# An interaction network for recommendation: the last tile's sum on TensorE, the scores as a column, two sums moved

**Trace summary.** One profiled execution on the slowest core, in us unless ns is written; L12 is line 12 of the kernel. 1 busy time (PEld: TensorE's weight loads), 2 busy tenths in 40 slices (PEclk: granted clock), 3 DMA queues, 4 the chain that ended last, 5 costly groups with the idle time before them and its releaser, 6 DMA issues.

```text
span 321.2 us, 5070 instructions; the slowest of 8 cores (318.0 to 321.2 us)
## 1 busy us (share of the span) xinstructions
PE 307.2 (96%) x1334; PEld 231.5 (72%) x1334; DVE 266.7 (83%) x652; ACT 255.7 (80%) x926; POOL 226.1 (70%) x223
## 2 busy tenths in 40 slices
PE   8968999999999999999999999999999999999997
PEld 3646878676776866677777677777777777897874
DVE  3549979889799899789878997889968997968972
ACT  1249888795987996988989888998899988957861
POOL 6557788988888889987988798785545455314570
DMA  6543231414202912500250025003300000000000
GB/s 165 147 150 73 48 75 16 102 30 90 54 4 66 257 49 74 113 2 5 39 147 2 5 45 142 4 4 89 93 0 3 1 0 2 0 0 3 1 0 0
DMA packets 14001, 16.89 MB, mean 53 GB/s; under 512 B 3622, under 2 KB 10046, under 8 KB 13845
## 3 DMA queue, kind: packets, MB, share of 16 engines
q1 hardware_dynamic: 11125, 15.89, 18.0%
q0 software_dynamic: 2848, 0.68, 3.0%
HBM read 15.31 MB, written 1.24 MB: 52 GB/s over the span
## 4 chain that ended last, share of the span: by engine, by line
PE 52%; ACT 21%; DVE 15%; issue 8%; DMA 2%; SPq 1%; DVEq 0%; ACTq 0%
PE ps L888 14%; PE ps L892 12%; PE ps L889 12%; ACT ps L578 10%; PE ps L790 9%; ACT lanes L578 8%; DVE lanes L703 5%; DVE lanes L698 4%; DVE pair L610 2%; DMA w2x<-w 2%; DVE w2l L657 2%; PE ps L835 1%; ACT x1h L510 1%; ACT x1f L511 1%; PE ps L853 1%
## 5 line engine op out<-in xcount | busy, mean ns | idle before, releaser
L888 PE MATMUL ps<-w2h,x1h 128*128 128x512 f32 (+1 forms) x320 | 143.6, 449 | 6.2 <-DVE lanes L698 3.9
L578 ACT ACTIVATE ps<-ps,x 128x128 f32<-128x128 f32 x484 | 134.0, 395 | 15.3 <-PE ps L892 13.7
L892 PE MATMUL ps<-w2h,x1l 128*128 128x512 f32 (+1 forms) x320 | 124.3, 389 | 1.6 <-issue 1.3
L889 PE MATMUL ps<-w2l,x1h 128*128 128x512 f32 (+1 forms) x320 | 123.5, 386 | 0.0
L703 DVE SCALAR_TENSOR_TENSOR lanes<-ps,x,lanes 128x128 f32<-128x128 f32 x412 | 115.0, 339 | 9.9 <-PE ps L892 5.5
L423 POOL DMA_INDIRECT emb<-table,rows x89 | 98.1, 1102 | 26.7 <-issue 11.8
L578 ACT ACTIVATE lanes<-ps,x 128x128 f32<-128x128 f32 x352 | 102.9, 426 | 16.1 <-PE ps L892 13.9
L698 DVE TENSOR_TENSOR lanes<-ps,lanes 128x512 f32<-128x512 f32 x121 | 81.8, 680 | 17.6 <-ACT ps L578 13.5
L453 POOL TENSOR_TENSOR lanes<-lanes 128x512 f32<-128x512 f32 (+2 forms) x93 | 82.6, 888 | 8.8 <-DVE lanes L698 2.5
L888 PEld LDWEIGHTS ps<-w2h,x1h 128*128 128x128 f32 x320 | 60.2, 188 | 31.8 <-DVE lanes L698 10.2
L443 POOL TENSOR_TENSOR lanes<-lanes 128x512 f32<-128x512 f32 x32 | 43.2, 1351 | 48.4 <-DVE lanes L698 32.0
(11 more groups left out here) (55 smaller groups left out, 121.0 us busy)
## 6 DMA issues: line engine op xcount, KB each, us to landing
fac<-fields SPq DMA_DIRECT2D x25, 234.0 KB
fac<-fields SPq DMA_DIRECT2D x10, 175.5 KB
w2x<-w SPq DMA_DIRECT2D x3, 512.0 KB
emb<-table,rows POOLq DMA_INDIRECT x89
mlps<-mlp SPq DMA_DIRECT2D x1, 1410.0 KB, 9.0
fac<-fields SPq DMA_DIRECT2D x10, 117.0 KB
fields<-emb SPq DMA_DIRECT2D x15, 53.6 KB
w2x<-w SPq DMA_DIRECT2D x1, 580.5 KB
```

What stands on the lines that cost most here:

```text
L578: scale = act.activation(to[:, at], bank[:, at], ACT.Copy, scale=x0[:, t, m:m + 1])
L888: pe.matmul(dst, hi, w2h[:, w], start=True, stop=False)
L889: pe.matmul(dst, hi, w2l[:, w], start=False, stop=False)
L892: pe.matmul(dst, lo, w2h[:, w], start=False, stop=True).then_inc(bank_full, 1)
```

**Timings so far.**

| what | value |
|---|---|
| time, median of 3 runs | 322.54 us (321.33 to 323.26) |
| profiled execution: its own time / span of its slowest core | 323.05 / 321.2 us |
| spans of the 8 cores | 318.0 to 321.2 us |
| granted TensorE clock, mean of a core | 1.0 (0.995 on one core) |
| TensorE busy | 307.2 us (96%) |
| VectorE busy | 266.7 us (83%) |
| ScalarE busy | 255.7 us (80%) |
| GpSimd busy | 226.1 us (70%) |
| VectorE tensor_reduce of the last tile | 312.85 to 314.11 us |
| span's end behind the issue of the last store (319.70 us) | 1.5 us |

**Reference program.**

```python
def _cin_layer(x0, xk, W, b):
    out = jnp.einsum('bhd,bmd,shm->bsd', xk, x0, W) + b[None, :, None]
    return jax.nn.relu(out)
e = jnp.stack([tbl_0[ids[:, 0]], ..., tbl_38[ids[:, 38]]], axis=1)   # (2048, 39, 16)
x1 = _cin_layer(e, e, W1, b1)      # (2048, 128, 16)
x2 = _cin_layer(e, x1, W2, b2)     # (2048, 128, 16)
z = jnp.concatenate([x1.sum(axis=-1), x2.sum(axis=-1)], axis=-1)
h = jnp.concatenate([z, dense_ctx], axis=1)
h = jnp.maximum(h @ W_top1 + b_top1, 0.0)     # 272 -> 512
h = jnp.maximum(h @ W_top2 + b_top2, 0.0)     # 512 -> 256
y = h @ W_top3                                # 256 -> 1
```

**Change tried.** Five parts. (1) In the last matmul the activations are the weights and the 256 weights of the last layer move, so the 128 scores come as a column over 128 partitions; the copy is 128x1 and the store writes 4 bytes from each partition. (2) `sum_x1` of the chunks from the sixth on moves on VectorE from the chunk's first tile (bank 8) to its fourth (bank 1). (3) `sum_x2` is done for two tiles in a row, one of them a tile later than before. (4) In the last tile bank 7 is scaled by ScalarE into a free lane and no longer added by VectorE, GpSimd folds the second lane once instead of twice, the VectorE reduce is gone, and TensorE adds ten blocks of 128x128 by matmuls with the identity into one bank: four of bank 7, four of lane one, two of lane two. ScalarE's ReLU reads that bank. (5) Three matmuls that kept TensorE occupied in this wait are gone; one fourth of the first MLP layer's early part runs between the ReLU and the sum, one fourth behind the sum.

```diff
-LAST = Kind({0: 0, 2: 1, SHORT: 2}, (3, 4, 7),
-            ((1, 1, 0), (4, 3, 1), (5, 5, 0), (6, 4, 1), (8, 8, 0), (9, 7, 0), (9, 9, 0)), 4)
+LAST = Kind({0: 0, 2: 1, SHORT: 2}, (3, 4), ((1, 1, 0), (4, 3, 1), (5, 5, 0), (6, 4, 1), (8, 8, 0)), 2, (7,), (9,))
...
-    plan("sum_x1", TILE0[q], 8, q)
+    plan("sum_x1", TILE0[q] + (3 if q >= WHOLE else 0), 1 if q >= WHOLE else 8, q)
...
-    at = (t + 3, 3)
+    at = (t + 3 + (t + 1) % 2, 3)
...
-                sp.dma_start(out[at, :].rearrange("n a -> a n"), y[:, at]).then_inc(y_out, 16)
+                sp.dma_start(out[at, :], y[:, k:k + 1]).then_inc(y_out, 16)
...
-                        elif step < KIND[t - 1].steps - 1:
+                        elif step < KIND[t - 1].steps:
                             fold_two(t - 1, step)
...
-                act.copy(y[:, k * MR:(k + 1) * MR], ps[0:1, Y_BANK[k], N2 * MR:(N2 + 1) * MR]).then_inc(y_set, 1)
+                act.copy(y[:, k:k + 1], ps[0:MR, Y_BANK[k], N2 * MR:N2 * MR + 1]).then_inc(y_set, 1)
...
-            def sum_last(t):
-
-                rest = lanes[:, t % SETS, :, :].rearrange("p l n -> p (l n)")[:, 0:LANE + S]
+            def add_own(t, n):
+
+                to = lanes[:, t % SETS, 0, :]
                 dve.wait_ge(added, ADDED0[t + 1])
-                dve.wait_ge(tree, STEPS0[t] + KIND[t].steps - 1)
-                wait(dve, x2_set, t - SETS + 1)
-                dve.tensor_reduce(x2s[:, t % SETS, :], rest.rearrange("p (b s) -> p s b", s=S), AX.X, ALU.add).then_inc(tree, 1)
+                dve.wait_ge(bank_full, t * NB + n + 1)
+                for b in range(BLOCKS[n]):
+                    at, m = slice(b * S, (b + 1) * S), FIELD0[n] + b
+                    dve.scalar_tensor_tensor(out=to[:, at], in0=bank_at(t, n)[:, at], scalar=x0[:, t, m:m + 1],
+                                             in1=to[:, at], op0=ALU.mult, op1=ALU.add).then_inc(last_added, 1)
...
-                    mm = pe.matmul(ps[0:1, Y_BANK[k], N2 * MR:(N2 + 1) * MR], wt3s[:, j:j + 1], h2[:, j, :], start=(j == 0),
+                    mm = pe.matmul(ps[0:MR, Y_BANK[k], N2 * MR:N2 * MR + 1], h2[:, j, :], wt3s[:, j:j + 1], start=(j == 0),
                                    stop=(j == N2 - 1))
...
+            def add_block(lane, b, start=False, stop=False):
+
+                return pe.matmul(ps[:, SUM_BANK, 0:S], ident[:, :], lane[:, b * S:(b + 1) * S], start=start, stop=stop)
+
+            t = NT - 1
+            one, two, apart = lanes[:, t % SETS, 0, :], lanes[:, t % SETS, 1, :], lanes[:, (t + 1) % SETS, 0, :]
+            wait_consumed(NT * NB - RING + 1)
+            pe.wait_ge(scaled, scaled_by(t, LAST.apart[0]))
+            for b in range(BANK):
+                add_block(apart, b, start=(b == 0))
+            *others, last = due("sum_x2", NT, 0)
+            for i, turns in others:
+                sum_x2(i, turns)
+            for b in range(BANK // 2):
+                pe.wait_ge(last_added, b + 1)
+                add_block(one, b)
+            pe.wait_ge(tree, STEPS0[t + 1])
+            for b in range(BANK >> (LAST.steps - 1)):
+                add_block(two, b)
+            for b in range(BANK // 2, BANK):
+                pe.wait_ge(last_added, b + 1)
+                mm = add_block(one, b, stop=(b == BANK - 1))
+            mm.then_inc(last_sum, 1)
+
             wait_consumed(NT * NB - RING)
-            layer1_rest(NM - 1, N1 // 2, N1)
-            *others, last = due("sum_x2", NT, 0)
-            for t, turns in others:
-                sum_x2(t, turns)
-            for i in range(1, 5):
+            layer1_rest(NM - 1, N1 // 2, N1 - 1)
+            sum_x2(*last)
+            layer1_rest(NM - 1, N1 - 1, N1)
+            for i in range(2, 5):
                 wait_consumed(NT * NB - RING + i)
-            keep_warm(WARM_AT_END, WARM_BANK)
-            sum_x2(*last)
```

More of the change, by code:

```diff
@@ L107 @@
     steps: int
+    apart: tuple = ()
+    own: tuple = ()
     @property
     def act_banks(self):
-        return sorted([*self.lane_of, *self.in_place])
+        return sorted([*self.lane_of, *self.in_place, *self.apart])
     def sum_of(self, n):
@@ L127 @@
              ((1, 1, 0), (3, 3, 1), (5, 5, 0), (6, 4, 1), (7, 7, 0), (9, 9, 0), (NB + 1, 8, 1)), 4)
-LAST = Kind({0: 0, 2: 1, SHORT: 2}, (3, 4, 7),
-            ((1, 1, 0), (4, 3, 1), (5, 5, 0), (6, 4, 1), (8, 8, 0), (9, 7, 0), (9, 9, 0)), 4)
+LAST = Kind({0: 0, 2: 1, SHORT: 2}, (3, 4), ((1, 1, 0), (4, 3, 1), (5, 5, 0), (6, 4, 1), (8, 8, 0)), 2, (7,), (9,))
 KIND = [LAST if t == NT - 1 else LIGHT if CHUNK_OF[t] == NQ - 1 else LOADED for t in range(NT)]
-assert all(sorted([*(n for _, n, _ in k.sums), *k.lane_of]) == list(range(NB)) for k in KIND)
+assert all(sorted([*(n for _, n, _ in k.sums), *k.lane_of, *k.apart, *k.own]) == list(range(NB)) for k in KIND)
 SCALED0 = [sum(len(k.act_banks) for k in KIND[:t]) for t in range(NT + 1)]
@@ L152 @@
 Y_BANK = [X1] * (NM - 1) + [(NT * NB + 3) % RING]
-WARM_BANK = (NT * NB + 4) % RING
+SUM_BANK = (NT * NB + 1) % RING
 EXTRA = 1 + S + TR
@@ L172 @@
 WARM_A_GATHER = 1
-WARM_AT_END = 3
 TURN_AT = [(0, 0)] * NQ
@@ L267, in cin_kernel @@
         w1t = sb("w1t", [KR, KT, S])
-        x2s = sb("x2s", [P, SETS, S])
         x2r = sb("x2r", [P, SETS, S])
@@ L280, in cin_kernel @@
         h2 = sb("h2", [P, N2, MR])
-        y = sb("y", [1, ROWS_PER_CORE])
+        y = sb("y", [MR, NM])
         ps = ctx.enter_context(nc.psum_tensor("ps", [P, 8, 512], F32))
@@ L318, in cin_kernel @@
         tree = sem("tree")
+        last_added = sem("last_added")
+        last_sum = sem("last_sum")
         x2_set = sem("x2_set")
@@ L513, in relu_x2 @@
             def relu_x2(t):
-                act.wait_ge(tree, STEPS0[t + 1])
+                if t == NT - 1:
+                    act.wait_ge(last_sum, 1)
+                    total = ps[:, SUM_BANK, 0:S]
+                else:
+                    act.wait_ge(tree, STEPS0[t + 1])
+                    total = lanes[:, t % SETS, 0, 0:S]
                 wait(act, z2_sum, t - SETS + 1)
-                act.activation(x2r[:, t % SETS, :], x2s[:, t % SETS, :] if KIND[t] is LAST else lanes[:, t % SETS, 0, 0:S], ACT.Relu).then_inc(x2_set, 1)
+                act.activation(x2r[:, t % SETS, :], total, ACT.Relu).then_inc(x2_set, 1)
             def relu_h1(k):
@@ L575, in _ @@
                         to = lanes[:, r, kind.lane_of[n], :] if n in kind.lane_of else bank
+                        if n in kind.apart:
+                            act.wait_ge(x2_set, t - SETS + 2)
+                            to = lanes[:, (t + 1) % SETS, 0, :]
                         for b in range(BLOCKS[n]):
@@ L735, in _ @@
                         copy_z2(k)
-            t = NT - 1
-            sum_last(t)
+            for n in LAST.own:
+                add_own(NT - 1, n)
             copy_z2(NM - 1)
@@ L757, in wait_consumed @@
                     return
-                if n in KIND[t].lane_of:
+                if n in KIND[t].lane_of or n in KIND[t].apart:
                     pe.wait_ge(scaled, scaled_by(t, n))
```

**Outcome.** The kernel now needs 2.8% more time.

| | before | after |
|---|---|---|
| time, median | 322.49 us (4 runs, 321.33 to 323.26) | 331.71 us (4 runs, 331.27 to 333.31) |
| ratio, 95% interval | 1 | 1.0275 (1.0238 to 1.0313) |
| profiled execution: own time / span of its slowest core | 323.05 / 321.2 us | 331.86 / 330.1 us |
| last store issued, earliest and latest of the 8 cores | 316.44 and 319.70 us | 314.59 and 315.62 us |
| spans of the 8 cores | 318.0 to 321.2 us | 321.3 to 330.1 us |

The kernel became 9.2 us slower, although every core issues its last store earlier than before. The four cores of before that were fastest issue it at 316.4 to 317.0 us; all eight of after do so by 315.6. The loss is behind that.

What follows compares the result with a forecast made beforehand. TensorE's nearly gapless stream of banks and the serial tail were taken to bound the kernel; 0.8 + 0.1 - 0.3 + 0.7 = 1.3 us saved, 322.54 to 321.2 us, range 319.6 to 322.9.

Steps and rivals of the forecast that it cites:

- The store loses 0.3 us: Last store, issued at 319.70 us before: one run of 512 bytes becomes 128 pieces of 4 bytes, estimated 0.3 us lost.
- the worst case named beside it: Small writes land 1.5 us later and the moved sum delays VectorE in the fourth tile: about 323.2 us.
- The tail up to the multiplication with z2 becomes 0.8 us shorter: After the last bank, without VectorE's add and reduce, that multiplication begins at 314.5 instead of 315.28 us: 0.8 us saved.
- The column form saves 0.1 us ahead of the store: Last matmul and copy with scores as a column: perhaps 0.1 us saved before the store.
- The stream of banks gains 0.7 us: Moving x1's sum off a chunk's first tile shortens TensorE's waits, some 0.1 to 0.2 us in five chunks, 0.7 together.
- Pairing the sums of x2 gives almost nothing: In the stream, a sum costs 0.12 us and lengthens the next matmul 0.11; a second loads its own weights twice again.
- the fifth saving: Stream of banks: one of the five chunks' expected returns of some 0.1 to 0.2 us from moving x1's sum.

Runs made afterwards that it cites:

- neighbouring pieces in the scratch tensor: Row-form kernel plus a second store of 128 neighbouring 4-byte pieces to a scratch tensor, instead of 512 bytes apart; 333.58 us beside 321.0 us of the kernel before.
- the run with seven stores: Row-form kernel plus seven successive scratch stores varying piece size, spacing and partitions; time not comparable, neighbouring 4-byte pieces from 128 partitions landed in median 7.9 us.

**Why the forecast was wrong: the store.**

Main cause. The column form makes the last store write 128 scores as 128 separate 4-byte pieces that are neighbours in memory. Before, one piece of 512 bytes landed about 1.5 us after its issue (issue at 319.70 us, end of the span at 321.2 us). After, it landed 6 to 15 us after its issue, and as the time is that of the slowest of eight cores, nearly the worst of it counts: on the slowest core the store was issued at 314.71 us and the program ended at 330.1. With the row form put back alone the changed kernel took 0.9954 (0.9922 to 0.9987) of the time before; with the column form put alone into the kernel before it took 1.0328 (1.0275 to 1.0380). The full change took 1.0275.

Step by step:

- *The store loses 0.3 us.* This is the step that failed. It was put in as an estimate with no row behind it, and the worst case named beside it was 1.5 us later; measured, it was 5 to 13 us later. The mechanism was missed too: the forecast counted the pieces. But what counts is where the pieces lie: a store of 128 pieces of 4 bytes, 512 bytes apart, landed in 1.4 to 1.5 us on every core, and 128 pieces of 512 bytes in 1.6 us. Neighbouring 4-byte pieces, with nothing else changed in the program, took 7.2 to 15.1 us.
- *The tail up to the multiplication with z2 becomes 0.8 us shorter.* Right in mechanism, a little large: the distance from the last bank's last matmul to that multiplication fell from 5.29 to 4.71 us, 0.58 us. VectorE's add and reduce are gone, as forecast. What is left follows one another on TensorE: the ten blocks with three small sums among them, a quarter of the first layer, the last sum and another quarter. The twenty passes of the blocks took 2.71 us (1.13 and 1.58), so the 0.13 us a pass was good. The three small sums were taken at 0.12 us each, 0.36 in all, and held the blocks up for 0.59 us (307.01 to 307.60 us): that is the 0.2 us missing.
- *The column form saves 0.1 us ahead of the store.* Right: 4.39 us from the multiplication with z2 to the store with the row, 4.30 us with the column.
- *The stream of banks gains 0.7 us, from the sum of x1 moved within its chunk, 0.1 to 0.2 us in each of five chunks.* The gain is there and larger. From first to last bank the median of the eight cores fell from 287.6 to 286.3 us, and to 286.7 us in the kernel with the row form, so 0.9 to 1.3 us. On the same core of both profiles the four chunks of four tiles ahead of the last took 1.31 us less, 0.33 us each. The mechanism is borne out by the chain of waits: before, the sum of x1 stood on it with 0.26 us in each of these four chunks, 1.04 us together, on every core; after, in none. In the last chunk it stood on no chain, so the fifth saving was not there to be had. No run moved the sum alone, so that the rest of the gain is its own too is not shown.
- *Pairing the sums of x2 gives almost nothing.* The trace bears it out for TensorE's own time. Before, by the chain of waits, one sum took 0.12 us and made the next matmul 0.34 instead of 0.23 us long, 0.23 us in all and 0.46 for two. After, a pair reads (start us, us, what)

```profile
154.23 0.34 PE ps L812 x4
154.57 0.34 PE ps L900
```

  which is 0.34 and again 0.11 us, 0.45 for two.

Without the store and the column form the terms of the forecast, 0.8 and 0.7 us, come to 1.5 us of gain, and the kernel with the row form gained about 1.5 us (0.46% of 322.8, by the interval 0.4 to 2.5 us). That the two agree so well is partly luck, as the tail gained less and the stream more than forecast, and the interval is wide. These terms were off by tenths of a microsecond; the store was off by some ten microseconds, and it was the one that no row priced.

**What to carry to other kernels.**

A transfer changed from one run to many small pieces needs a measured landing time of that very pattern before it is put on the critical end of a kernel; its issue (0.24 against 0.35 us) and its packets (through in half a microsecond) did not tell when it lands. A result that leaves in 4-byte pieces should not be laid side by side in memory by a store: here a 128-column matmul pass and a one-partition copy, 0.09 us dearer, avoid it. On a kernel over eight cores a wait that varies from 6 to 15 us costs close to its worst, so look at all cores' spans: 321.3 to 330.1 us here, with all stores issued between 314.59 and 315.62 us.

**What the runs showed of the hardware that was not expected.**

- In three profiles the landings of neighbouring 4-byte pieces from 128 partitions fall into two groups, 6 to 9 us and 13 to 15 us, and which cores have which differs: cores 0, 3 and 6 are slow in the profile of after, cores 0, 3, 5 and 6 with neighbouring pieces in the scratch tensor, cores 3, 5 and 7 in the run with seven stores. In these three no two cores of a pair 0/1, 2/3, 4/5 or 6/7 were in the slow group together, and the slow one of a pair was each time the one that issued its store later, counted from its own start. The Trainium skill, "HBM Reference", section "Specifications (TRN2)", says that two cores share one domain of the memory. That the two of a pair queue behind each other is a guess from this, and no run here tried it. Other executions do not fit so simply: with the column alone both cores 0 and 1 were late (12.7 and 11.2 us), in the fourth execution of after cores 0 and 1 had spans of 326.6 and 329.5 us and cores 6 and 7 of 325.6 and 328.6, and with the column alone cores 4 and 5 once had 330.8 and 330.6.
- Where all engines wait for the late store, TensorE's granted clock falls: 1.00 up to 316.0 us on core 3, a mean of 0.56 from there to 329.6, near the lower of its two levels (1.2 GHz; the higher is 2.4). TensorE's last matmul had ended at 314.5 us. It explains the means of 0.981 on the slow cores; it is a result of the wait and no cause, since there is nothing left to compute.
